# Bilinear attention on eight cores: softmax shifts as a row on each head's partitions, regrouped matmuls, key-tile sums split over two engines

## What was changed

The diagonal matrices go. Minus the maxima of a pair are turned by TensorE into a row per head in unused columns of the bank `den` (`turn`), ScalarE copies the two rows into the first partition of each head's 64 in a bf16 tile that is zero elsewhere (`shifts`), and the shift's matmul of ones now contracts over the head's own 64 partitions. In an item the four score matmuls come first and then the four shift matmuls; the values come before the maxima. The running sum is split: GpSimd adds the even key tiles, VectorE the odd ones (`odd_sums`), each one addition for an item and none for the first item of a pair, and the denominators are accumulated from both.

```diff
--- before.py
+++ after.py
@@ -1826,7 +1826,7 @@
 
     D = P // 2
     PAIRS = kT.shape[1]
-    X_own, ident = G["X_own"], G["ident"]
+    X_own, U, ident = G["X_own"], G["U"], G["ident"]
     ITEMS = OWN_NT * NC
     KT = NT // ITEMS
     N = PAIRS * ITEMS
@@ -1841,9 +1841,10 @@
         negm = [S.sb(f"negm{n}", [P, OWN_NT, 2]) for n in range(2)]
         kb = [S.sb(f"kb{n}", [P, T], BF16) for n in range(2)]
         qb = [S.sb(f"qb{n}", [P, OWN], BF16) for n in range(2)]
-        diag = [S.sb(f"diag{n}", [P, 2, OWN_NT, P], BF16) for n in range(2)]
+        shift = [S.sb(f"shift{n}", [P, OWN], BF16) for n in range(2)]
         pt = [part(2 * KT * OWN).rearrange("p (h k q) -> p h k q", h=2, k=KT) for n in range(SLOTS)]
         acc = [part(2 * OWN).rearrange("p (h q) -> p h q", h=2) for n in range(2)]
+        acc_odd = [U[:, TC * n:TC * (n + 1), :].rearrange("p (h i) f -> p h (i f)", h=2) for n in range(2)]
         rden = S.sb("rden", [P, OWN])
         os_ = [part(OWN) for n in range(2)]
         ysb = S.sb("ysb", [P, OWN])
@@ -1855,6 +1856,9 @@
         head = lambda h: slice(h * D, (h + 1) * D)
 
         scores = lambda j: s2[:, :, :, :].rearrange("p h k q -> p h (k q)") if j < LEAD and j % 2 else s1[:, :, :]
+
+        sums = lambda n: (ITEMS - 1) * (n // ITEMS) + max(n % ITEMS, 1)
+        row = lambda h: slice(D * h, D * h + 1)
         with nc.Block() as block:
             @block.tensor
             def _(pe):
@@ -1876,16 +1880,28 @@
                     else:
                         pe.wait_ge(S("most"), LEAD)
                     if m == 0:
-                        pe.wait_ge(S("diag"), 4 * (p + 1))
+                        pe.wait_ge(S("shift"), 2 * (p + 1))
                     for k in range(KT):
                         for h in range(2):
                             nc.tensor.matmul(s2[:, h, k, :], kT[head(h), p, (KT * m + k) * P:(KT * m + k + 1) * P],
-                                             qT[head(h), p, :], start=True, stop=False)
+                                             qT[head(h), p, :], start=k == 0, stop=False)
+                    for k in range(KT):
                         for h in range(2):
-                            mm = nc.tensor.matmul(s2[:, h, k, :], onesb[:, :],
-                                                  diag[p % 2][:, h, :, :].rearrange("p t q -> p (t q)"),
-                                                  start=False, stop=True)
+                            mm = nc.tensor.matmul(s2[:, h, k, :], onesb[head(h), :], shift[p % 2][head(h), :], start=False,
+                                                  stop=k == KT - 1)
                     mm.then_inc(S("s2"), 1)
+
+                def turn(p):
+                    pe.wait_ge(S("negm"), p + 1)
+                    if p >= 2:
+                        pe.wait_ge(S("rden"), p - 1)
+                    if p:
+                        pe.wait_ge(S("shift"), 2 * p)
+                    for h in range(2):
+                        for t in range(OWN_NT):
+                            mm = nc.tensor.matmul(den[row(h), OWN + t * P:OWN + (t + 1) * P], negm[p % 2][:, t, h:h + 1], ident[:, :],
+                                                  start=True, stop=True)
+                    mm.then_inc(S("turned"), 1)
 
                 def values(n):
                     p, m = n // ITEMS, n % ITEMS
@@ -1900,11 +1916,15 @@
                     mm.then_inc(S("values"), 1)
 
                 def denominators(p):
-                    pe.wait_ge(S("acc"), ITEMS * (p + 1))
+                    pe.wait_ge(S("acc"), (ITEMS - 1) * (p + 1))
+                    pe.wait_ge(S("acc_odd"), (ITEMS - 1) * (p + 1))
+                    pe.wait_ge(S("shift"), 2 * min(p + 2, PAIRS))
                     if p:
                         pe.wait_ge(S("rden"), p)
                     for h in range(2):
-                        mm = nc.tensor.matmul(den[head(h), 0:OWN], ones[:, 0:D], acc[p % 2][:, h, :], start=True, stop=True)
+                        nc.tensor.matmul(den[head(h), 0:OWN], ones[:, 0:D], acc[p % 2][:, h, :], start=True, stop=False)
+                    for h in range(2):
+                        mm = nc.tensor.matmul(den[head(h), 0:OWN], ones[:, 0:D], acc_odd[p % 2][:, h, :], start=False, stop=True)
                     mm.then_inc(S("den"), 1)
 
                 def output(p):
@@ -1912,20 +1932,21 @@
                     nc.tensor.matmul(yT[:, 0:OWN], wo[:, p, :], os_[p % 2][:, :], start=p == 0,
                                      stop=p == PAIRS - 1).then_inc(S("yT"), 1)
 
-                pe.wait_ge(S("ones"), 2)
-
-
+                pe.wait_ge(S("ones"), 4)
                 for j in range(LEAD):
                     maxima(j)
                     for _ in range(IDLE_EACH if j < LEAD - 1 else IDLE_LAST):
                         nc.tensor.matmul(yT[:, :], onesb[:, :], kb[0][:, 0:CH], start=True, stop=True)
+                turn(0)
                 for n in range(N + BEHIND + 4):
+                    if 0 <= n - BEHIND < N:
+                        values(n - BEHIND)
                     if n + LEAD < N:
                         maxima(n + LEAD)
-                    if 0 <= n - BEHIND < N:
-                        values(n - BEHIND)
                     if n < N:
                         weights(n)
+                    if n % ITEMS == ITEMS - 2 and n // ITEMS + 1 < PAIRS:
+                        turn(n // ITEMS + 1)
                     p, m = (n - BEHIND - 2) // ITEMS, (n - BEHIND - 2) % ITEMS
                     if m == ITEMS - 1 and p >= 0:
                         denominators(p)
@@ -1939,12 +1960,14 @@
 
             @block.scalar
             def _(act):
-                def diagonals(p):
-                    act.wait_ge(S("negm"), p + 1)
+                def shifts(p):
+                    act.wait_ge(S("turned"), p + 1)
+                    if p >= 2:
+                        act.wait_ge(S("s2"), ITEMS * (p - 1))
+                    else:
+                        act.wait_ge(S("ones"), 4)
                     for h in range(2):
-                        for t in range(OWN_NT):
-                            nc.scalar.activation(diag[p % 2][:, h, t, :], ident[:, :], ACT.Copy,
-                                                 scale=negm[p % 2][:, t, h:h + 1]).then_inc(S("diag"), 1)
+                        nc.scalar.activation(shift[p % 2][row(h), :], den[row(h), OWN:2 * OWN], ACT.Copy).then_inc(S("shift"), 1)
 
                 def rounded(p):
                     if p >= 2:
@@ -1954,18 +1977,19 @@
 
                 rounded(0)
                 rounded(1)
-                diagonals(0)
+                shifts(0)
                 for n in range(N):
                     p, m = n // ITEMS, n % ITEMS
                     act.wait_ge(S("s2"), n + 1)
                     if n >= SLOTS:
                         act.wait_ge(S("values"), n - SLOTS + 1)
-                        act.wait_ge(S("acc"), n - SLOTS + 1)
+                        act.wait_ge(S("acc"), sums(n - SLOTS))
+                        act.wait_ge(S("acc_odd"), sums(n - SLOTS))
                     nc.scalar.activation(pt[n % SLOTS][:, :, :, :].rearrange("p h k q -> p (h k q)"),
                                          s2[:, :, :, :].rearrange("p h k q -> p (h k q)"), ACT.Exp,
                                          scale=scale).then_inc(S("exp"), 1)
                     if m == ITEMS - 2 and p + 1 < PAIRS:
-                        diagonals(p + 1)
+                        shifts(p + 1)
                     if m == 2 and p + 2 < PAIRS:
                         rounded(p + 2)
                 act.wait_ge(S("yT"), PAIRS)
@@ -1975,17 +1999,15 @@
             def _(pool):
                 for n in range(N):
                     p, m = n // ITEMS, n % ITEMS
-                    total, item = acc[p % 2][:, :, :], pt[n % SLOTS]
-                    pool.wait_ge(S("exp"), n + 1)
-                    if m == 0 and p >= 2:
-                        pool.wait_ge(S("den"), p - 1)
-                    if m == 0:
-                        pool.tensor_tensor(total, item[:, :, 0, :], item[:, :, 1, :], ALU.add).then_inc(S("acc"), 1)
-                    else:
-                        pool.wait_ge(S("acc"), n)
-                        pool.tensor_tensor(total, total, item[:, :, 0, :], ALU.add).then_inc(S("first"), 1)
-                        pool.wait_ge(S("first"), n - p)
-                        pool.tensor_tensor(total, total, item[:, :, 1, :], ALU.add).then_inc(S("acc"), 1)
+                    total = acc[p % 2][:, :, :]
+                    if m:
+                        pool.wait_ge(S("exp"), n + 1)
+                        if m == 1 and p >= 2:
+                            pool.wait_ge(S("den"), p - 1)
+                        if m > 1:
+                            pool.wait_ge(S("acc"), sums(n) - 1)
+                        pool.tensor_tensor(total, pt[(n - 1) % SLOTS][:, :, 0, :] if m == 1 else total, pt[n % SLOTS][:, :, 0, :],
```

(18 more changed lines are left out.)

## What the kernel has to compute

```python
q = apply_rotary(q, cos, sin) * DHEAD ** (-0.5)
k = apply_rotary(k, cos, sin)
kt = jnp.einsum('bhnd,hde->bhne', k, W_bilinear)
sim = jnp.einsum('bhid,bhjd->bhij', q, kt)
attn = jax.nn.softmax(sim, axis=-1)
out = jnp.einsum('bhij,bhjd->bhid', attn, v)
out = out.transpose(0, 2, 1, 3).reshape(b, n, INNER)
return out @ Wo
```

## Where the time went without the edit

| | |
|---|---|
| time, median of 3 (lowest, highest) | 1635.35 us (1634.55, 1679.07) |
| the profiled execution | 1617.76 us, span 1616.0 us on the slowest core (1606.7 to 1616.0) |
| granted TensorE clock, mean of the cores | 0.900 to 0.903; 1.00 in the stretch 1370 to 1520 us |
| busy share of the span | PE 83%, PEld 45%, DVE 63%, ACT 38%, POOL 25% |
| scores in fp32, L1882 | 512 records, 89.8 us |
| shifts, L1885 | 256 records, 50.2 us |
| values, L1897 | 512 records, 69.3 us |
| exponential, L1964 | 64 of 1024 ns, 65.5 us |
| reduction for the maxima, L1995 | 64 of 1222 ns, 77.8 us |
| sums on GpSimd, L1983, L1986, L1988 | 120 of 1265 to 1268 ns, 152.0 us |
| reciprocal for the denominators, L2007 | 8 of 1758 ns |

### Profiler output for the unedited kernel

One profiled execution on the slowest core, in us unless ns is written; L12 is line 12 of the kernel. 1 busy time (PEld: TensorE's weight loads), 2 busy tenths in 40 slices (PEclk: granted clock), 3 DMA queues, 4 the chain that ended last, 5 costly groups with the idle time before them and its releaser, 6 DMA issues. The chain is left out here.

```text
span 1616.0 us, 27923 instructions; the slowest of 8 cores (1606.7 to 1616.0 us)
## 1 busy us (share of the span) xinstructions
PE 1345.7 (83%) x11086; PEld 729.2 (45%) x11086; DVE 1018.5 (63%) x2107; ACT 611.2 (38%) x1180; POOL 399.9 (25%) x305
## 2 busy tenths in 40 slices
PE   3775468999968636999999999995995998999984
PEld 1232257888855311334333334344672443444433
DVE  3998456767643748888888888417736755444413
ACT  2010331000014311666666666874751023444332
POOL 2666224221010800000000000000003632776760
PEclk8998577999958758999999999996997999999996
DMA  4000100000000151002002000003001100000001
GB/s 120 0 0 0 28 15 2 4 3 3 3 1 4 58 152 32 10 2 42 2 2 42 3 1 2 2 1 108 1 1 31 40 9 1 1 1 1 1 1 40
DMA packets 16425, 31.28 MB, mean 19 GB/s; under 512 B 5508, under 2 KB 9732, under 8 KB 15772
## 3 DMA queue, kind: packets, MB, share of 16 engines
q1 hardware_dynamic: 16296, 29.50, 6.7%
HBM read 22.67 MB, written 6.62 MB: 18 GB/s over the span
## 5 line engine op out<-in xcount | busy, mean ns | idle before, releaser
L1134 DVE TENSOR_REDUCE caq_most<-caq_s 128x1 f32<-128x512 f32 (+3 forms) x640 | 347.4, 604 | 81.6 <-PE caq_s L1020 47.3
L1114 ACT ACTIVATE caq_pt<-caq_s 128x512 f32<-128x512 f32 (+3 forms) x640 | 296.2, 541 | 189.1 <-PE caq_s L1038 131.6
L1020 PE MATMUL caq_s<-ca_ks,ca_qs 128*128 128x512 bf16 (+3 forms) x640 | 226.0, 360 | 41.4 <-DMA ca_ks<-ca_rows 23.1
L1038 PE MATMUL caq_s<-ca_qs,ca_ks 128*128 128x512 bf16 (+3 forms) x640 | 213.0, 352 | 6.4 <-DMA ca_qs<-ca_row 5.9
L1055 PE MATMUL caq_pv<-caq_pt,ca_vh 128*32 128x512 f32 (+3 forms) x1280 | 150.0, 541 | 2.0 <-ACT caq_os L1103 2.0
L1995 DVE TENSOR_REDUCE bas_most<-bas_s 128x2 f32<-128x1024 f32 x64 | 77.8, 1222 | 87.3 <-PE bas_s L1868 87.2
L1038 PEld LDWEIGHTS caq_s<-ca_qs,ca_ks 128*128 128x128 bf16 x640 | 61.5, 98 | 143.1 <-ACT caq_pt L1114 94.6
L1020 PEld LDWEIGHTS caq_s<-ca_ks,ca_qs 128*128 128x128 bf16 x640 | 62.6, 98 | 113.3 <-DVE caq_most L1134 67.6
L1964 ACT ACTIVATE ahead_room<-bas_s 128x1024 f32<-128x1024 f32 x64 | 65.5, 1024 | 126.2 <-PE bas_s L1885 125.5
L1882 PE MATMUL bas_s<-ba_qT,ba_kT 64*128 64x256 f32 x512 | 89.8, 428 | 1.6 <-ACT ahead_room L1964 0.8
L1986 POOL TENSOR_TENSOR ahead_room<-ahead_room 128x512 f32<-128x512 f32 x56 | 71.0, 1268 | 51.6 <-ACT ahead_room L1964 51.6
(11 more groups left out here) (396 smaller groups left out, 2504.2 us busy)
## 6 DMA issues: line engine op xcount, KB each, us to landing
ca_rows<-ca_parts SPq DMA_DIRECT2D x12, 512.0 KB
ca_qs<-ca_rows SPq DMA_DIRECT2D x16, 192.0 KB
ca_ks<-ca_rows SPq DMA_DIRECT2D x16, 192.0 KB
bak_w<-in_ba_w SPq DMA_DIRECT2D x8, 320.0 KB, 2.8
m_up<-in_moe_up SPq DMA_DIRECT2D x2, 640.0 KB
m_down<-in_moe_down SPq DMA_DIRECT2D x2, 640.0 KB, 7.7
la_cos<-in_la_cos SPq DMA_DIRECT2D x1, 1024.0 KB
la_sin<-in_la_sin SPq DMA_DIRECT2D x1, 1024.0 KB
```

What stands on the lines that cost most here:

```text
L1020: mm = nc.tensor.matmul(s1[m % RING][:, 0:width], qs[q % 2][:, h, i * P:(i + 1) * P], ks[q % 2][:, h // 2, k * CH:k * CH + width], start=T ...
L1038: mm = nc.tensor.matmul(bank(j)[:, lo:CH], ks[q % 2][:, h // 2, k * P:(k + 1) * P], qs[q % 2][:, h, c * CH + lo:(c + 1) * CH], start=True, ...
L1114: nc.scalar.activation(pt[n % SLOTS][:, h, lo:CH], bank(j)[:, lo:CH], ACT.Exp, scale=scale).then_inc(S("exp"), 1)
L1134: nc.vector.tensor_reduce(most[b % 2][:, h, i, k:k + 1], s1[m % RING][:, 0:width], AX.X, ALU.max).then_inc(S("max"), 1)
```

## Expected

TensorE (3.25 us an item) and the score-buffer loop (3.09 us) were taken to bound the last attention. About 39 us saved less some 13 us given back, net about 26 of 1635 us, gave 1609 us, range 1594 to 1624.

## Measured

The edit saved 2.4% of the run time.

The kernel takes 1594.63 us (median of 4, 1593.67 to 1596.17) where before takes 1634.96 us: 40.3 us less, ratio 0.9757 with a 95% interval of 0.9738 to 0.9777. That is faster by over 2%, a class to which the forecast gave 0.32 (0.66 went to a time within 2%). The time is inside the predicted range by 0.6 us, at its lower edge; the forecast gain was 26 us. Some executions take a few per cent longer, with a lower granted clock on the cores of one die or both (of the kernel before, 1679.07 us); the ratios, and the whole times of the experiments, leave them out.

The account below looks back on a forecast made before the run.

Parts of the forecast that it names:

- The bound: Last attention, 64 items: with maxima TensorE is full at 3.25 us an item; without them the score-buffer loop takes 3.09 us.
- The block, 1.3 to 1.4 us instead of 1.91: Scores and shifts of an item: fewer 64/128-row switches, two heads' shifts side by side; scores 1.1 us, shifts 0.25 us.
- The item, 2.6 us for TensorE and 2.5 us for the loop: Each of 64 items in the last attention, with the shorter block: 0.6 us saved, about 39 us in all.
- Given back, 13 us: Extra work once for each of 8 head pairs: key rounding, turning the maxima, denominators; some 13 us lost.
- rounding the keys: On ScalarE, no longer fits its gap, which shrinks from 2.07 to about 1.45 us: 0.6 us more per head pair.
- the turn: Four fp32 matmuls that turn the maxima, once for each of 8 head pairs: about 0.6 us.
- the extra denominator matmuls: Two more matmuls for the denominators, once for each of 8 head pairs: 0.4 us.
- VectorE and GpSimd: VectorE gets 0.6 to 0.7 us beside its 1.22 us reduction, staying below 2.6 us; GpSimd loses half of 2.5 us.
- the rival: VectorE and GpSimd slow each other, reductions set a 3.3 us period, time near 1645 us; over 2% slower given 0.02.

Follow-up runs that it names:

- the regrouped kernel: Kernel before with only the order in an item changed, four score matmuls and then four shift matmuls, still over 128 partitions: 1607.16 us, ratio 0.9922.

## Looking back

### Why the time fell by 40 us, and what the prediction had right and wrong

The main cause is the shift as a row on each head's own 64 partitions. Put alone into the kernel before, it shortens the stretch from the first to the last exponential from 209.7 to 173.8 us, 35.9 of the 39.8 us that the whole change saves there; the whole kernel took 1583.28 us with it, beside 1618.20 us for the kernel before. The other parts were taken out of the kernel after one at a time: the values before the maxima save 6.7 us (with that order undone the stretch is 176.7 instead of 169.9 us), the split of the sums costs 2.8 us (all sums on GpSimd: 167.1 us), and the regrouping of scores and shifts saves 0.1 us (interleaved again: 170.0 us). Together that is 35.9 + 6.7 - 2.8 + 0.1 = 39.9 us, against 39.8 measured for the whole change, so the parts add up.

How the row works: TensorE's block of scores and shifts alternated between matmuls of 64 rows (scores) and 128 rows (shifts), and after each change inside it the next weight load sat idle for 0.21 to 0.33 us. Timeline of the kernel before, core 4:

```profile
1443.55 0.11 PEld L1885 LDWEIGHTS bas_s<-bas_diag,bas_onesb 128*128 128x128 bf16 x2 [0.33 <-issue]
...
1443.87 0.10 PEld L1868 LDWEIGHTS bas_s<-bas_kb,bas_qb 64*128 64x128 bf16 x2 [0.21 <-issue]
```

With the shift on 64 rows the block has no change inside it, and the two heads' shift matmuls run side by side. The item fell from 3.25 to 2.51 us by this alone. Of the 0.74 us, about 0.22 is the running side by side: four more such matmuls cost 0.22 us in the kernel after, where the four of before stood in line at about 0.44 (an estimate: twice that; in the regrouped kernel four of them in a row take 0.61 us where two take 0.39, which is 0.11 us each). The other 0.5 us is put down to the changes; taking one pair of them out of the kernel before, by the order alone, saved 0.31 us of an item and 18.3 us of the stretch. The Trainium skill, "TensorEngine Tiling (Array Packing)", section "Key Properties", says that changing the tiling mode drains TensorE and that different tiles run loads and matmuls in parallel. The traces agree with both: idle times of 0.21 to 0.39 us at the weight loads after a change, none inside the block of the kernels with the row, and 0.11 us for a pair of shift matmuls.

Point by point:

- *The bound.* The prediction had TensorE full at 3.25 us for an item and the loop of block, exponential (1.02 us) and 0.05 us just under it at 3.09 us. Right: shortening the block shortened both.
- *The block, 1.3 to 1.4 us instead of 1.91.* Right in kind, slightly long: 1.28 us. It credited the regrouping first, but that is worth nothing beside the row; alone it would have been worth 18.3 us. The two parts remove the same cost.
- *The item, 2.6 us for TensorE and 2.5 us for the loop.* The loop was right (2.47 us, and it sets the item), but TensorE takes 2.42 us. The saving of 0.6 us an item is the first term that was mis-sized: 39 us were forecast for the 64 items and 47.5 us came (plain items of before add up to 52 x 3.25 + 11 x 3.10 = 203.1 us, those of after to 63 x 2.47 = 155.6 us). Most of the 8.5 us was already there with the row alone, whose plain items add up to 52 x 2.51 + 11 x 2.47 = 157.7 us: where maxima follow the block, the change of form from the last shift to them goes too, and TensorE's item falls by 0.74 us and not by 0.6. The other 2.1 us come from the new order of values and maxima, which the forecast put at nothing.
- *Given back, 13 us.* The second mis-sized term: it was 7.7 us (what lies above the plain items is 209.7 - 203.1 = 6.6 us before and 169.9 - 155.6 = 14.3 us after). Here too the order counts: with the maxima first it would have been 176.7 - 157.7 - 6.6 = 12.4 us. With the values first the denominators are followed by matmuls of their own form (0.70 us up to the next weight load instead of 1.01), and after the output TensorE no longer waits for VectorE (0.63 us up to the next load instead of 0.90).
- *The prices in it.* Where each stands alone they nearly held: rounding the keys 0.56 us (forecast 0.6), the turn 0.49 us (0.6), the extra denominator matmuls 0.38 us for a pair (0.4). But each was counted eight times, and all were added up. In the stretch the rounding comes six times and the turn and the denominators seven times. And the rounding was hidden in five of its six places: from the item that it holds up to the output, three items of after take 3.03 + 2.72 + 3.17 = 8.92 us, and the same three take 2.47 + 3.28 + 3.17 = 8.92 us in the pair where no rounding is left to do. While the exponential waits for the rounding, TensorE does the matmuls of the denominators. So the rounding cost 0.56 us in all where 4.8 had been set down, the turns 3.3 us where 4.8 had, and denominators and output 3.8 us more than before where 3.2 had.
- *VectorE and GpSimd.* VectorE's additions were forecast at 0.6 to 0.7 us beside its 1.22 us reductions and take 0.68; that held. Of the rival (the two slow each other so that the reductions set a period of 3.3 us) only the first half came: they slow each other, but off the path. VectorE still waits 39.7 us in all for TensorE ahead of its 64 reductions (87.2 us before), and the reductions keep their 1.22 us.
- Net forecast 39 - 13 = 26 us, measured 47.5 - 7.7 = 39.8 us. Both errors point the same way, which is why the time ended at the low edge of the range, 0.6 us inside it. That it still lay inside is luck: the same kernel before took 1634.96 us in one set of executions and 1618 us in another. And "within 2%", held twice as likely as "faster", did not come.

What wasn't tried: a shift that stands on 64 rows without its heads running side by side. So the division of the 0.74 us is an estimate from three runs, not a direct measurement.

### What to carry to other kernels

Count the changes between array forms in TensorE's order, not only its matmuls: here they took about as much time as the shift's own matmuls (0.5 and 0.44 us of an item, both estimates), and the remedy was to give a small operand (a broadcast row) the form of its neighbours. Two remedies for the same cost don't add up; take one out to see what the other is worth. When a loop of one buffer and an engine's own sum are nearly equal, as 3.10 and 3.25 us here, ask what both become, and count extra work in places where the engine would wait anyway at nothing: the rounding of the keys lengthened one item by 0.56 us and, where the denominators followed, the three items together by nothing.

### What the runs showed of the hardware that was not expected

That VectorE's and GpSimd's additions would slow each other was foreseen; the rows show how. VectorE's addition of two SBUF tensors and GpSimd's addition take turns. Timelines of after, core 5, and of the kernel after with TensorE's maxima put back ahead of its values, core 0:

```profile
1526.75 0.69 DVE L2033 TENSOR_TENSOR U<-U,ahead_room 128x512 f32<-128x512 f32 x1 [2.15 <-ACT ahead_room L1988]
...
1526.80 1.77 POOL L2009 TENSOR_TENSOR ahead_room<-ahead_room 128x512 f32<-128x512 f32 x1 [1.07 <-ACT ahead_room L1988]
```

```profile
1434.48 1.26 POOL L2009 TENSOR_TENSOR ahead_room<-ahead_room 128x512 f32<-128x512 f32 x1 [3.76 <-ACT ahead_room L1988]
...
1434.74 1.56 DVE L2033 TENSOR_TENSOR U<-ahead_room 128x512 f32<-128x512 f32 x1
```

Who starts first keeps its time (0.69 and 1.26 us); the other one takes about 0.5 us more (1.77 instead of 1.27) or 0.9 us more (1.56 instead of 0.68). In their other overlaps in these two traces, too, it is the later one that is longer. The Trainium skill, "SBUF — State Buffer", section "SBUF: two separate sides", describes the pair of ports that both share as an exclusive lock that the first holds for its whole instruction, for a VectorE instruction with two SBUF inputs too; these lines agree to within 0.15 us (waiting for the other's end and then running in full would give 1.91 and 1.68 us, measured 1.77 and 1.56). VectorE's reduction from PSUM keeps 1.22 us beside GpSimd's additions, before and after.
